# Last batch row of a decoder block: cross scores issued one pair ahead, values one step later, odd heads copied by VectorE

## The edit

In the last row alone, the scores get banks S0 and S1 for one pair and S2 and S3 for the next, and TensorE issues the first pair ahead of the loop and every further pair one pair ahead. The turned probabilities alternate between T0 and T1 and no longer use S0. The values of four heads are multiplied one step later (steps 8, 12, 16, 19 in place of 7, 11, 15, 19). VectorE copies all odd heads and head 14 (9 of 16, 6 before). The turned tokens and router scores move to banks X and T1 for the most part, all three router scores to X. ScalarE makes the high parts of weight pieces 1 to 3 in the steps after the last exponential, and GpSimd the low part of piece 3 after its power for the layer norm. The 24 semaphore increments that open the expert stage move from TensorE's program to that of SP.

```diff
--- before.py
+++ after.py
@@ -42,6 +42,9 @@
 BREATHERS = (5, 9, 14)
 HEAD_START = 2
 VECTOR_TURNS = (1, 5, 9, 13, 14, 15)
+VALUE_STEPS = ((7, 11, 15, 19), (8, 12, 16, 19))
+LATE_TURNS = (1, 3, 5, 7, 9, 11, 13, 14, 15)
+LATE_SCORES = (0, 2, 0, 2, 0, 2, 0, 2)
 ATT_SCALE = 1.0 / float(np.sqrt(np.float32(QK)))
 X_SCALE = 1.0 / float(np.sqrt(np.float32(XD)))
 LN_EPS, RMS_EPS = 1e-5, 1e-6
@@ -298,19 +301,28 @@
         def ps(name):
             return pst[plan.bank(name)]
 
-        LATE_BANKS = ("T0", "T1", "S2", "S3", "X")
+        LATE_BANKS = ("S0", "S1", "S2", "S3", "T0", "T1", "X")
         late = BankPlan({b: sem(f"late_full_{b}") for b in LATE_BANKS},
                         {b: sem(f"late_free_{b}") for b in LATE_BANKS})
-        ONE_BANK = [h for h in range(NH) if plan.bank(("pxT", h)) == "T0"]
-        for n, h in enumerate(ONE_BANK):
-            late.add(("pxT", h), f"T{n % 2}")
-        for n, name in enumerate((*(("x2T", j, c) for j in range(EARLY) for c in range(NC)),
-                                  *(("route", j) for j in range(EARLY)))):
-            late.add(name, ("S2", "S3", "X")[n % 3])
+        for name, bank in ((("x2T", 0, 0), "S2"), (("x2T", 0, 1), "S3"), (("x2T", 1, 0), "X"), (("x2T", 1, 1), "T1"),
+                           (("x2T", 2, 0), "X"), (("x2T", 2, 1), "T1"), *((("route", j), "X") for j in range(EARLY))):
+            late.add(name, bank)
+        for h in range(NH):
+            late.add(("pxT", h), f"T{h % 2}")
+        for h in range(NH):
+            late.add(("sx", h), f"S{LATE_SCORES[h // 2] + h % 2}")
 
         def px(i, h):
 
-            return (late, ("pxT", h), 0) if i == NB - 1 and h in ONE_BANK else (plan, ("pxT", h), i)
+            return (late, ("pxT", h), 0) if i == NB - 1 else (plan, ("pxT", h), i)
+
+        def sx(i, h):
+
+            return (late, ("sx", h), 0) if i == NB - 1 else (plan, ("sx", h), i)
+
+        def on_vector(i, h):
+
+            return h in (LATE_TURNS if i == NB - 1 else VECTOR_TURNS)
 
 
         w_first = sb("w_first", [P, NC, PA])
@@ -690,13 +702,14 @@
                 for k in range(3, CUT):
                     if following is not None:
                         head_step(following, k)
-                    elif k == 3:
-                        for piece in range(1, 4):
-                            split_weights(piece, slice(0, 1024), 1)
+                    elif k in (3, 4):
+                        split_weights(k - 2, slice(0, 1024), 1)
                     if k == 7:
                         pool.wait_ge(var_sb.sem, var_sb.at(i, 2))
                         pool.tensor_tensor(rstd[:, :], ve[:, :], halves[:, 0:NT], ALU.pow
                                            ).then_inc(rstd_sb.sem, 1)
+                if following is None:
+                    split_weights(3, slice(0, 1024), 1)
 
 
             def row(i, following):
@@ -896,7 +909,7 @@
                     last.then_inc(exp_done.sem, 1)
 
                 def turn_probs_x(h):
-                    if h in VECTOR_TURNS:
+                    if on_vector(i, h):
                         return
                     if h >= PT_SLOTS:
                         act.wait_ge(pv_done.sem, pv_done.at(i, NH + h - PT_SLOTS + 1))
@@ -909,8 +922,10 @@
                         turn_probs_x(h - 3)
                     if h < NH:
                         exps_x(h)
-                    if h in (11, 19):
-                        heads_out(i, "ox", (h - 11) // 8)
+                    if following is None and NH <= h < NH + 3:
+                        split_high(h - NH + 1)
+                    if h in (12 if following is None else 11, 19):
+                        heads_out(i, "ox", h // 16)
                     if following is not None and h >= NH:
                         head_step(following, h - NH)
                     yield
@@ -918,6 +933,9 @@
                     for k in range(4, CUT):
                         head_step(following, k)
 
+            def split_high(piece):
+                act.copy(sh.w_hi0[:, piece, :], sh.w_raw[:, piece, :]).then_inc(s_split0_hi, 1)
+
             def row(i, following):
                 yield from heads(i)
                 yield from cross(i, following)
@@ -963,9 +981,7 @@
                     yield
                 yield
                 act.wait_ge(s_raw0, 48)
-                for piece in range(4):
-                    act.copy(sh.w_hi0[:, piece, :], sh.w_raw[:, piece, :]).then_inc(s_split0_hi, 1)
-                    yield
+                split_high(0)
 
             interleave(row(NB - 1, None), expert_front())
 
@@ -1313,21 +1329,21 @@
                 def scores_x(h):
 
                     dve.wait_ge(exp_done.sem, exp_done.at(i, NH + h - 1))
-                    f = ("sx", h)
-                    dve.wait_ge(plan.full_sem(f), plan.after(f, i))
+                    turns, f, row_ = sx(i, h)
+                    dve.wait_ge(turns.full_sem(f), turns.after(f, row_))
                     dve.sem_inc(s_pass, 1)
                     for q in range(NT):
                         ins = dve.tensor_tensor_reduce(
-                            out=smx[:, h % 2, T * q:T * q + T], in0=ps(f)[:, T * q:T * q + T],
+                            out=smx[:, h % 2, T * q:T * q + T], in0=pst[turns.bank(f)][:, T * q:T * q + T],
                             in1=fill, scale=1.0, scalar=LOW, op0=ALU.add, op1=ALU.max,
                             accum_out=mx[:, h % 2, q:q + 1])
-                    ins.then_inc(plan.free_sem(f), 1)
-                    dve.wait_ge(plan.free_sem(f), plan.after(f, i))
+                    ins.then_inc(turns.free_sem(f), 1)
+                    dve.wait_ge(turns.free_sem(f), turns.after(f, row_))
                     dve.tensor_scalar(nmx[:, h % 2, 0:NT], mx[:, h % 2, 0:NT], -X_SCALE, None, ALU.mult
                                       ).then_inc(score_sb.sem, 1)
 
                 def turn_probs_x(h):
-                    if h not in VECTOR_TURNS:
+                    if not on_vector(i, h):
                         return
                     turns, f, row_ = px(i, h)
                     dve.wait_ge(turns.full_sem(f), turns.after(f, row_))
@@ -1735,19 +1751,23 @@
                 yield
 
                 pe.wait_ge(plan.free_sem("kx"), plan.after("kx", i))
+                if following is None:
+                    pe.wait_ge(plan.free_sem("vx"), plan.after("vx", i))
 
                 def scores_x(h0):
                     pe.wait_ge(qx_sb.sem, qx_sb.at(i, h0 // 4 + 1))
                     for h in (h0, h0 + 1):
-                        pe.wait_ge(plan.free_sem(("sx", h)), plan.before(("sx", h), i))
+                        turns, f, row_ = sx(i, h)
+                        pe.wait_ge(turns.free_sem(f), turns.before(f, row_))
                     b, a = h0 // 8, h0 // 4 % 2
                     for q in range(NT):
                         for h in (h0, h0 + 1):
                             strip = slice(HD * (h % 4), HD * (h % 4) + HD)
-                            last = mm(ps(("sx", h))[:, T * q:T * q + T], qx[strip, a, b, P * q:P * q + P],
+                            turns, f, row_ = sx(i, h)
+                            last = mm(pst[turns.bank(f)][:, T * q:T * q + T], qx[strip, a, b, P * q:P * q + P],
                                       kx[strip, b, :])
                             if q == NT - 1:
-                                last.then_inc(plan.full_sem(("sx", h)), 1)
+                                last.then_inc(turns.full_sem(f), 1)
 
                 def turn_probs_x(h):
                     turns, f, row_ = px(i, h)
@@ -1777,13 +1797,16 @@
                             if k == NT - 1:
                                 last.then_inc(pv_done.sem, 1)
 
+                if following is None:
+                    scores_x(0)
                 for h in range(NH + 4):
-                    if h < NH and h % 2 == 0:
-                        scores_x(h)
+                    ahead = 0 if following is not None else 2
+                    if h + ahead < NH and h % 2 == 0:
+                        scores_x(h + ahead)
                     if 3 <= h < NH + 3:
                         turn_probs_x(h - 3)
-                    if h >= 4 and (h - 4) % QUAD == QUAD - 1:
-                        values_x(h - 4 - (QUAD - 1))
+                    if h in VALUE_STEPS[following is None]:
+                        values_x(QUAD * VALUE_STEPS[following is None].index(h))
                     if following is not None and h >= NH:
                         head_step(following, h - NH)
                     yield
@@ -1862,8 +1885,7 @@
         return turns.free_sem(f), turns.after(f, i)
 
     last = NB - 1
-    banks = {"S0": end(plan, ("pxT", NH - 4), last), "S1": end(plan, ("sx", NH - 1), last),
-             "S2": end(late, ("route", 0), 0), "S3": end(late, ("route", 1), 0), "X": end(late, ("route", 2), 0),
+    banks = {**{f"S{h % 4}": end(late, ("sx", h), 0) for h in range(NH - 4, NH)}, "X": end(late, ("route", 2), 0),
```

(4 more changed lines are left out.)

## What the kernel has to compute

```python
# cross-attention: 16 heads of 16 features, 256 queries and 256 keys in each row
qm, km, vm = split(q @ Wq.T + bq), split(k @ Wk.T + bk), split(v @ Wv.T + bv)
scores = einsum('bnlh,bnph->bnlp', qm, km) / sqrt(16)
attn = softmax(where(mask, scores, -1e8), axis=-1)
out = einsum('bnlp,bnph->bnlh', attn, vm) @ Wo.T + bo
x = layernorm(x + out)
# experts: router scores, top 2 of 8, softmax; every expert is computed for every token
h = relu(einsum('btd,edh->bteh', x, W1) + b1)          # 256 -> 1024
y = einsum('bteh,ehd->bted', h, W2) + b2                # 1024 -> 256
x = layernorm(x + einsum('bte,bted->btd', router, y))
```

## Baseline

| | before |
|---|---|
| median of three executions | 1801.5 us |
| the profiled execution | 1801.23 us, its span 1799.5 us |
| busy share of the span | PE 96%, PEld 75%, DVE 71%, POOL 58%, ACT 49% |
| first scores of the second head pair of the last row | 1033.28 us |
| first scores of the eighth pair of the last row | 1064.10 us |
| first matmul of the experts | 1079.32 us |

### Profiler output for the unedited kernel

One profiled execution on the slowest core, in us unless ns is written; L12 is line 12 of the kernel. 1 busy time (PEld: TensorE's weight loads), 2 busy tenths in 40 slices (PEclk: granted clock), 3 DMA queues, 4 the chain that ended last, 5 costly groups with the idle time before them and its releaser, 6 DMA issues. The chain is left out here.

```text
span 1799.5 us, 34079 instructions
## 1 busy us (share of the span) xinstructions
PE 1726.6 (96%) x11512; PEld 1343.4 (75%) x11512; DVE 1276.6 (71%) x4143; ACT 881.0 (49%) x2827; POOL 1040.0 (58%) x1451
## 2 busy tenths in 40 slices
PE   7899999999999999999999879999999999999998
PEld 4576665765765766766766648999899989998997
DVE  4668878878878877788788657866756575657556
ACT  1665856856846937847658653221322132213221
POOL 2454654745645835746656466764766486648553
PEclk9999999999999999999999989999999999999999
DMA  5000000000000000000000102101010101010001
GB/s 175 7 1 8 7 8 7 2 8 7 2 8 7 1 8 7 2 8 7 2 8 2 48 1 71 48 1 43 5 48 1 48 1 48 1 48 1 1 1 48
DMA packets 24670, 33.91 MB, mean 19 GB/s; under 512 B 5104, under 2 KB 20976, under 8 KB 24368
## 3 DMA queue, kind: packets, MB, share of 16 engines
q1 hardware_dynamic: 24496, 31.73, 5.4%
HBM read 29.62 MB, written 2.10 MB: 18 GB/s over the span
## 5 line engine op out<-in xcount | busy, mean ns | idle before, releaser
L1989 POOL TENSOR_TENSOR h_lo<-h_sb,h_hi 128x512 fp32r<-128x512 f32 x256 | 363.4, 1448 | 109.0 <-DVE h_hi L2164 109.0
L2035 ACT ACTIVATE h_sb<-ps_H,b_sb 128x512 f32<-128x512 f32 x256 | 176.7, 690 | 505.0 <-PE ps_H L2203 483.4
L635 POOL TENSOR_TENSOR pr<-pr,rden 128x128 f32<-128x128 f32 (+2 forms) x768 | 308.1, 437 | 115.6 <-DVE rden L1197 115.6
L2164 DVE CAST h_hi<-h_sb 128x512 fp32r<-128x512 f32 x256 | 243.4, 969 | 127.4 <-ACT h_sb L2035 127.3
L840 ACT ACTIVATE pr<-sm,nmx 128x128 f32<-128x128 f32 (+2 forms) x768 | 311.4, 410 | 32.4 <-DVE nmx L1216 32.3
L2203 PE MATMUL ps_Y<-w_hi,h_hi 128*128 128x256 f32 x1024 | 286.5, 280 | 0.0
L2203 PE MATMUL ps_Y<-w_hi,h_lo 128*128 128x256 f32 x1024 | 286.5, 280 | 0.0
L2203 PE MATMUL ps_Y<-w_lo,h_hi 128*128 128x256 f32 x1024 | 286.4, 280 | 0.0
L670 POOL TENSOR_TENSOR pr<-pr,rden 128x256 f32<-128x256 f32 x256 | 152.3, 617 | 177.2 <-DVE rden L1197 176.4
L1208 DVE CUSTOM_DVE_ANT_0 sm<-ps_S,cmask 128x128 f32<-128x128 f32 (+2 forms) x768 | 191.4, 307 | 34.0 <-PE ps_S L1412 19.2
L2203 PE MATMUL ps_H<-x_hi,w_hi 128*128 128x512 f32 x512 | 199.7, 390 | 1.9 <-POOL w_lo L677 1.9
(11 more groups left out here) (246 smaller groups left out, 3377.2 us busy)
## 6 DMA issues: line engine op xcount, KB each, us to landing
w_raw<-in_W SPq DMA_DIRECT2D x16, 1024.0 KB, 6.3
xin<-in_x SPq DMA_DIRECT2D x8, 256.0 KB, 3.4
cin<-in_ctx SPq DMA_DIRECT2D x8, 256.0 KB, 2.6
w_kw<-in_wink SPq DMA_DIRECT2D x2, 768.0 KB, 6.6
w_ks<-in_selk SPq DMA_DIRECT2D x2, 768.0 KB, 9.9
out<-x SPq DMA_DIRECT2D x3, 512.0 KB, 3.4
b_sb<-in_b SPq DMA_DIRECT2D x1, 1024.0 KB, 4.8
w_qd<-in_dq SPq DMA_DIRECT2D x1, 576.0 KB, 4.9
```

The source lines that it names most:

```text
L635: last = pool.tensor_tensor(p_, p_, rden[:, h % 2, n:n + 1].to_broadcast([P, width]), ALU.mult)
L1989: pool.tensor_tensor(h_lo[:, s % 2, ht, :], h_sb[:, ht % 4, :], h_hi[:, s % 2, ht, :].bitcast(F32), ALU.subtract).then_inc(lo_sb.sem, 1)
L2035: ins = act.activation(h_sb[:, ht % 4, :], pst[plan.bank(f)][:, :], ACT.Relu, bias=b1[:, 2 * i + s // NCH, ht:ht + 1])
L2164: dve.tensor_copy(h_hi[:, s % 2, ht, :], h_sb[:, ht % 4, :]).then_inc(hi_sb.sem, 1)
```

## Timing with the edit

The edit hardly moved the run time (-0.18%).

| | before | after |
|---|---|---|
| median of 20 executions each | 1801.1 us | 1796.65 us |
| lowest to highest | 1798.11 to 1804.75 us | 1794.28 to 1805.37 us |
| ratio after to before | | 0.9982, 95% interval 0.9975 to 0.9989 |
| the profiled execution, and its span | 1801.23, 1799.5 us | 1799.56, 1797.8 us |

By the ratio, which is taken over all executions, the kernel is faster by 0.18%, about 3.2 us; the medians lie 4.45 us apart. The profiled executions differ by only 1.7 us, and that can be told apart: in the execution after, at 705 us, TensorE's clock fell for a few matmuls and cost 1.3 us. That is three rows ahead of the last, where the change alters nothing.

What follows compares the result with a forecast made beforehand. TensorE was taken to bound the experts, a ring of engines the last row. Row terms 4 + 1.2 - 1 + 1 plus 1.7 at the hand-over gave about 7 us: 1794.5 us, range 1789 to 1799.5 us.

Steps and rivals of the forecast that it cites:

- The likeliest case: Whole kernel: faster by over 0.3%, chance 0.66; within 0.3% had 0.29, slower by over 0.3% had 0.05.
- TensorE bounds the experts, so whatever the row takes less, the kernel keeps.: Experts after the last row: TensorE sets their time, so all time saved in that row's cross-attention stays saved.
- The 24 increments, 1.7 us: Hand-over to the experts: semaphore increments explain TensorE's 1.92 us stand before the first matmul; moving them gives 1.7 us.
- The row's sum, 4 + 1.2 - 1 + 1 = 5.2 us: Last row's cross-attention: 4 last three periods, 1.2 two before, minus 1 shared bank X, 1 first pair.
- The first pair was to give 1 us: Start of the last row: issuing ahead gains only the first pair's idle time, about 1 us.
- The two periods up to the fifth pair's: Last row, the two periods before the last three, which also carry router scores: 1 to 1.5 us gained.
- The three up to the eighth pair's: Last row's last three periods, about 5.0 us each: at 3.6 us a pair they give 4 us.
- less 1 for the router scores in one bank: Last row: all three router scores share bank X and wait for ScalarE's copies, taking about 1 us back.
- the 3.6 forecast: Last row: new pace of 3.6 us a pair, as three engines still hand over to each other.
- the ring: Last row: engines waiting on each other set the pace; eighth pair's scores stood 2.07 us for ScalarE's copy from S0.
- The way to the other side: Last row and experts: X and T1 hold TensorE, its clock falls, GpSimd delays first low parts; end near 1804 us.

## Review

### Why the prediction was right and where it was wrong

The forecast was 1794.5 us, with 1789 to 1799.5 us as range; the measured median is 1796.65 us against 1801.1 us, ratio 0.9982 (0.9975 to 0.9989). The direction and the range held. The likeliest case, faster by over 0.3%, did not come: the gain is 0.18% by the ratio (3.2 us) and 4.45 us by the medians, where 7 us were summed up.

**The measured outcome and its cause.** The kernel is faster because TensorE now has a pair's scores ready before VectorE asks. It issues them one pair ahead, into a second pair of banks: VectorE's idle time before masking fell from 13.8 to 2.4 us, and the row's cross-attention took 40.20 us in place of 45.36. With the issue ahead undone alone, all other changes kept, that idle time was 8.7 us and the kernel took 1.0012 of the time before (1.0002 to 1.0021). The trace of that kernel accounts for only 2 of the 5 us by which it is slower than the kernel after; the rest is open.

The trace keeps 3.05 us of the 7.42 us gained at the first expert matmul, as the last router scores, 17.6 us into the experts, wait 2.46 us for VectorE's low part of the last rows, and the clock falls behind that wait. Two moves of the change bring this about together: the semaphore increments taken out of TensorE's program, and GpSimd's third low part put behind its power for the layer norm, where it slows VectorE. With either undone alone the wait was 0.42 and 0.23 us, and the stretch to the first outputs took 25.95 and 25.89 us in place of 29.67. This is shown by traces, one of each kernel. The whole times do not resolve it: the three kernels without the wait took 0.9988, 0.9980 and 0.9973 of the time before, none clear of the 0.9982 of the kernel after.

**"TensorE bounds the experts, so whatever the row takes less, the kernel keeps."** For the row itself this held in the traces: an earlier end of the row starts TensorE and VectorE earlier alike. The wait at the router was 2.33 to 2.46 us with rows of 40.20 to 44.90 us, and with the increments back alone 4.59 of the 5.14 us won in the row were left at the first outputs. It failed for what TensorE alone gained, behind the row. TensorE was busy in all of the first 25.30 us of the experts before, but VectorE finished its low part only 0.42 us ahead of the router scores. A fully busy engine says that nothing waits now, not that nothing would wait if it came earlier. Of the 4.37 us lost, 2.46 are the wait, and most of the other 1.9 us are matmuls at 1.2 GHz behind it. With the low part made two steps earlier on VectorE the wait and the slow matmuls were gone, and the stretch took 26.14 us.

**The 24 increments, 1.7 us.** This is the term of the sum that failed. What held the first expert matmul was read rightly, and the size a little short: the trace named GpSimd's low part as its releaser, but with the increments moved the gap from projection to matmul went from 3.88 to 1.62 us, and with them moved back it was 3.78 us. That is 0.09 us each. But the 2.2 us were not kept: with the increments moved back alone the trace was 1.54 us shorter at the first outputs than that of the kernel after, and the ratio stayed at 0.9988 (0.9978 to 0.9998). TensorE had only been made to wait at another place. With the third low part before the power the gain was kept in the trace: 68.48 us from the first scores to the first outputs, in place of 74.54 before and 71.49 after.

**The row's sum, 4 + 1.2 - 1 + 1 = 5.2 us.** Measured in the trace: 5.16 us. That the total fits is luck, as its parts do not. A period is the time from VectorE's masking of one pair to that of the next. The first pair was to give 1 us, and the two periods up to the third pair's masking gave 0.2. The two periods up to the fifth pair's gave 3.1 us where 1.2 were counted. The three up to the eighth pair's were to give 4 us, less 1 for the router scores in one bank; 15.16 us became 12.78, so 2.4 us. One of them took 5.91 us, as ScalarE stood 2.49 us for the third router scores; the last took 3.39 us, near the 3.6 forecast. From the eighth to the projection it took 0.6 us more. And kernels with the same row code had rows of 40.20 to 42.45 us in their traces, so the agreement to 0.04 us means nothing.

**What cuts the ring.** The forecast laid the gain to taking the turned heads out of the scores' bank. With the banks kept, but without the issue ahead, the later values and the odd heads on VectorE, the kernel took 0.9998 of the time before, though its row was 2.5 us shorter in the trace. With banks, later values and odd heads on VectorE but no issue ahead it took 1.0012. The bank was a wait (2.07 us at the eighth pair), but with it gone VectorE still stood 8.7 to 10.2 us before masking, as TensorE came to the scores late in its own order.

**The way to the other side.** It named the router scores in bank X and GpSimd's third low part behind the power. Both came true, in smaller size: the first cost 2.5 us in one period of the row, the second slowed VectorE's normalisation from 0.73 to 2.98 us. With the third low part put before the power again the normalisation took 0.74 us and the router waited 0.23 us. It went wrong in placing the damage at GpSimd's first low parts; it came over VectorE.

### What to carry to other kernels

Before counting a gain of a saturated engine as kept, ask whether the engines that feed it gain as much. A gain that all of them share, as here the shorter row, passes on. One that the engine has alone, as here the increments, is kept only up to the slack at the first place where it consumes what another engine makes: here 0.42 us, against 2.2 us gained. A second buffer paid here only with an order of issue that fills it early. Where an engine's program is fixed, a small job parked "where there is time" can delay the chain of another engine, so a moved job is checked against who shares its time, not only against its own deadline.

### What the runs showed of the hardware

- VectorE's normalisation of 128x256 f32 (two instructions) took 0.73 us alone and 2.98 us when it began 0.06 us behind a GpSimd instruction of 2.39 us; with that one moved away, 0.74 us. The first of the two took 2.61 us and the second 0.44: the first ended only behind the GpSimd instruction, and the second ran as if alone. The page "SBUF — State Buffer" of the Trainium skill, section "SBUF: two separate sides", says that the port pair that VectorE and GpSimd share is an exclusive lock, held for a whole instruction by whichever starts first, for an operation of VectorE in a two-port mode or with two inputs in SBUF. For this normalisation the traces agree.
- A semaphore increment at the head of an engine's program is not free: 24 of them took 2.2 us of TensorE, about 0.09 us each. The profile shows no instruction for them but idle time, once with GpSimd's name on it (1.92 us in the kernel before) and once as "issue" (1.81 us in the kernel with them moved back).
- TensorE's granted clock fell to 0.50 behind its wait of 2.46 us at the router, 1.2 us after the wait's end, though the engine had been busy without a gap for 17.6 us ahead of it. Behind the waits of 2.33, 2.41 and 2.43 us of three other kernels it fell too, and behind those of 0.42 and 0.23 us at the same place it did not. The page "TensorE: Matmul & The Clock Gate" of the Trainium skill, section "What's actually happening", says that the default state is throttled and that activity releases the throttle; these waits agree.
- The clock also falls at places that no edit touched, as at 705 us in the kernel after, and the times go with it. In 20 executions of the kernel after, those with a mean granted clock of 0.993 took 1794.3 to 1796.5 us, those with 0.989 took 1800.4 and 1805.4 us. In the eight traces all that lies behind the first outputs took 694.8 to 694.9 us, once 695.5, while the first scores came at 1028.3 to 1031.5 us and the stretch between took 68.5 to 76.1 us: what differs lies ahead of the experts' first outputs. So one trace's row length is a weak witness: with the odd heads back on ScalarE the row took 44.9 us in the trace, and the kernel was as fast as the one after. Why the kernel without the issue ahead ran at 0.9900 in the mean, the one before at 0.9908, and was slower than it though its traced stretch was 1.1 us shorter, stays open.
